# Each load contiguous in memory, and the limit of three loads under way kept for the first six only

**Profile.** How to read it: one execution, slowest core, us unless ns; L and a number is a source line. 1 busy time by engine, 2 the same in 40 slices (tenths; PEclk the granted TensorE clock), 3 DMA queues, 4 the chain that set the end, 5 groups by cost and what they waited for, 6 DMA issues and landing times.

```text
span 128.5 us, 2613 instructions; the slowest of 8 cores (123.8 to 128.5 us)
## 1 busy us (share of the span) xinstructions
PE 110.6 (86%) x771; PEld 98.4 (77%) x771; DVE 91.2 (71%) x174; ACT 59.6 (46%) x107; POOL 41.9 (33%) x93
## 2 busy tenths in 40 slices
PE   4999699949199973999999689899999999996990
PEld 1347599949199962999999689899997877883770
DVE  1268567543858225899999999679976459889782
ACT  4072937559299149994783962543021330300000
POOL 5308763540233304267777520044530200000000
PEclk9999999999959999689999999999999999999998
DMA  2978997879797928885784004000000000000301
GB/s 63 192 254 210 261 242 239 209 218 205 209 287 130 254 55 271 259 221 213 200 257 160 5 3 136 27 5 0 0 0 0 3 0 8 0 0 0 122 0 41
DMA packets 6957, 15.93 MB, mean 124 GB/s; under 512 B 1160, under 2 KB 1696, under 8 KB 6944
## 3 DMA queue, kind: packets, MB, share of 16 engines
q1 hardware_dynamic: 6944, 15.77, 43.8%
HBM read 15.24 MB, written 0.52 MB: 123 GB/s over the span
## 4 chain that ended last, share of the span: by engine, by line
DMA 35%; PE 23%; DVE 17%; issue 12%; ACT 3%; SPq 2%; POOL 2%; DVEq 1%; ACTq 0%; POOLq 0%
DMA x_in<-x_all 22%; DMA adj_in<-adj_shared 10%; PE bank L893 9%; DVE x L724 5%; DMA w_in<-w_exp 3%; PE bank L821 3%; PE bank L822 3%; PE bank L825 2%; PE bank L823 2%; PE bank L826 2%; DVE w_lo L578 2%; DVE xn_lo L530 2%; DVE scratch L569 2%; POOL rstd L398 1%; DVE adj_lo L543 1%
## 5 line engine op out<-in xcount | busy, mean ns | idle before, releaser
L821 PE MATMUL bank<-xn_hi,adj_hi 128*128 128x258 f32 x128 | 38.0, 297 | 9.2 <-DVE xn_lo L530 8.9
L823 PE MATMUL bank<-xn_hi,adj_lo 128*128 128x258 f32 x128 | 37.0, 289 | 0.0
L822 PE MATMUL bank<-xn_lo,adj_hi 128*128 128x256 f32 x128 | 36.8, 287 | 0.0
L821 PEld LDWEIGHTS bank<-xn_hi,adj_hi 128*128 128x128 f32 x128 | 25.0, 195 | 11.0 <-issue 10.9
L825 PE MATMUL bank<-xn_hi,mask 128*128 128x258 f32 x96 | 28.0, 292 | 0.0
L826 PE MATMUL bank<-xn_lo,mask 128*128 128x256 f32 x96 | 27.8, 289 | 0.0
L823 PEld LDWEIGHTS bank<-xn_hi,adj_lo 128*128 128x128 f32 x128 | 25.1, 196 | 0.0
L822 PEld LDWEIGHTS bank<-xn_lo,adj_hi 128*128 128x128 f32 x128 | 25.0, 196 | 0.0
L426 ACT ACTIVATE adj_hi<-adj_in 128x768 fp32r<-128x768 f32 x16 | 13.4, 840 | 21.6 <-DMA adj_in<-adj_shared 21.6
L433 ACT ACTIVATE x_in<-x_in,shift,rstd 128x256 f32<-128x256 f32 x32 | 18.0, 613 | 3.5 <-POOL shift L380 3.5
L826 PEld LDWEIGHTS bank<-xn_lo,mask 128*128 128x128 f32 x96 | 19.1, 199 | 0.0
(11 more groups left out here) (88 smaller groups left out, 138.6 us busy)
## 6 DMA issues: line engine op xcount, KB each, us to landing
adj_in<-adj_shared SPq DMA_DIRECT2D x16, 384.0 KB, 4.9
x_in<-x_all SPq DMA_DIRECT2D x16, 256.0 KB, 4.1
adj_tile<-adj_joined SPq DMA_DIRECT2D x4, 512.0 KB, 5.2
w_in<-w_exp SPq DMA_DIRECT2D x4, 512.0 KB, 5.5
x<-x_own SPq DMA_DIRECT2D x1, 512.0 KB, 6.2
out<-x SPq DMA_DIRECT2D x4, 128.0 KB, 1.9
work<-b_exp SPq DMA_DIRECT2D x3, 8.0 KB
gate_raw<-gate SPq DMA_DIRECT2D x1, 9.0 KB, 3.4
```

Of the source, the lines that this page charges most:

```text
L821: nc.tensor.matmul(agg[g][:, 0:DX], a_hi, x_hi, start=start, stop=False)
L822: nc.tensor.matmul(agg[g][:, 0:D], a_hi, x_lo, start=False, stop=False)
L823: mm = nc.tensor.matmul(agg[g][:, 0:DX], a_lo, x_hi, start=False, stop=stop)
```

**Old kernel.**

| | before |
|---|---|
| time, median of 3 runs | 131.31 us |
| time of the profiled execution | 129.99 us |
| its span, slowest core (all cores) | 128.5 us (123.8 to 128.5) |
| TensorE busy | 110.6 us (86%) |
| VectorE busy | 91.2 us (71%) |
| ScalarE busy | 59.6 us (46%) |
| DMA, read from HBM | 15.24 MB |
| issue to landing, median, x / adjacency piece | 4.1 / 4.9 us |

**Computes.**

```python
def _L0_gnn_ref(cur, incidence_m):
    mask = incidence_m > 0
    head = mask.astype(incidence_m.dtype)
    head = head / jnp.maximum(jnp.sqrt(jnp.sum(head * head, axis=-1, keepdims=True)), EPS)
    inc = incidence_m + head
    edge_fea = inc @ cur
    edge_degree = jnp.sum(inc, axis=-1, keepdims=True)
    return edge_fea / edge_degree

def _L0_ffn_ref(inputs, W_gate, b_gate, W_thr, b_thr, W_exp, b_exp):
    gate_logits = jax.nn.softmax(x @ W_gate + b_gate, axis=-1)
    thresholds = jax.nn.sigmoid(x @ W_thr + b_thr) * MAX_THRESHOLD
    adapted = gate_logits - thresholds
    weights = adapted * (adapted >= 0)
    wsum = jnp.sum(weights, axis=-1, keepdims=True)
    weights = weights / jnp.where(wsum == 0, 1, wsum)
    ex_out = jnp.einsum('td,edf->etf', x, W_exp) + b_exp[:, None, :]
    return jnp.einsum('etf,te->tf', ex_out, weights)

x = x + _L0_gnn_ref(_layernorm(x, axis=-1), adj)          # x: 4096 x 256
x = x + _L0_ffn_ref(_layernorm(x, axis=-1)[None], ...)[0]  # W_exp: 8 x 256 x 256
```

**Modification.** The DRAM inputs get the piece as their first dimension, so that each load reads one contiguous stretch (the host lays them out so). The wait for the landing of the load three before now holds only for the fourth, fifth and sixth load.

```diff
+FIRST_LOADS = 6
...
-    x_all = nc.dram_tensor("x_all", [P, J // ROW_PAIR, D * ROW_PAIR], F32, kind="ExternalInput").ap()
+    x_all = nc.dram_tensor("x_all", [CHUNKS, P, D * ROW_PAIR], F32, kind="ExternalInput").ap()
...
-    adj_shared = nc.dram_tensor("adj_shared", [P, CHUNKS, WIDTH], F32, kind="ExternalInput").ap()
-    adj_joined = nc.dram_tensor("adj_joined", [P, TILES, TILE], F32, kind="ExternalInput").ap()
-    w_exp = nc.dram_tensor("w_exp", [P, DH, E * D], F32, kind="ExternalInput").ap()
+    adj_shared = nc.dram_tensor("adj_shared", [CHUNKS, P, WIDTH], F32, kind="ExternalInput").ap()
+    adj_joined = nc.dram_tensor("adj_joined", [TILES, P, TILE], F32, kind="ExternalInput").ap()
+    w_exp = nc.dram_tensor("w_exp", [W_QUARTERS, P, TILE], F32, kind="ExternalInput").ap()
...
             def load(to, source, landed):
 
-                if len(under_way) >= IN_FLIGHT:
+                if IN_FLIGHT <= len(under_way) < FIRST_LOADS:
                     sp.wait_ge(under_way[-IN_FLIGHT], 16)
                 sp.dma_start(to, source).then_inc(landed, 16)
                 under_way.append(landed)
...
-                load(x_landing(k), x_all[:, k, :], x_landed[k])
+                load(x_landing(k), x_all[k], x_landed[k])
...
-                load(arrived(k), adj_shared[:, k, :], adj_landed[k])
+                load(arrived(k), adj_shared[k], adj_landed[k])
...
-                load(arrived(CHUNKS + i), adj_joined[:, i, :], adj_landed[CHUNKS + i])
+                load(arrived(CHUNKS + i), adj_joined[i], adj_landed[CHUNKS + i])
...
-                load(w_in[:, :], w_quarter(w_exp, q), w_landed[q])
+                load(w_in[:, :], w_exp[q], w_landed[q])
```

More of the change, by code:

```diff
@@ L963, in build_program, with in_pieces @@
     return nc
+def in_pieces(a):
+    return np.ascontiguousarray(a.transpose(1, 0, 2))
 def kernel(x, adj, L0_ffn_W_gate, L0_ffn_b_gate, L0_ffn_W_thr, L0_ffn_b_thr, L0_ffn_W_exp, L0_ffn_b_exp):
@@ L971 @@
     x_all = x.reshape(P, J // ROW_PAIR, ROW_PAIR, D).transpose(0, 1, 3, 2)
-    x_all = np.ascontiguousarray(x_all.reshape(P, J // ROW_PAIR, D * ROW_PAIR))
+    x_all = in_pieces(x_all.reshape(P, CHUNKS, D * ROW_PAIR))
     gate = np.concatenate([np.asarray(L0_ffn_W_gate), np.asarray(L0_ffn_W_thr)], axis=1)
@@ L975 @@
         "x_all": x_all,
-        "w_exp": np.ascontiguousarray(w_exp.reshape(E, DH, P, D).transpose(2, 1, 0, 3).reshape(P, DH, E * D)),
+        "w_exp": in_pieces(w_exp.reshape(E, DH, P, D).transpose(2, 1, 0, 3).reshape(P, W_QUARTERS, TILE)),
         "b_exp": np.asarray(L0_ffn_b_exp),
@@ L987 @@
             "x_own": np.ascontiguousarray(x[own].reshape(P, G, D)),
-            "adj_shared": np.ascontiguousarray(turned[:, :, :SHARED].reshape(P, CHUNKS, WIDTH)),
-            "adj_joined": np.ascontiguousarray(turned[:, :, JOINED].reshape(P, TILES, TILE)),
+            "adj_shared": in_pieces(turned[:, :, :SHARED].reshape(P, CHUNKS, WIDTH)),
+            "adj_joined": in_pieces(turned[:, :, JOINED].reshape(P, TILES, TILE)),
         })
```

**Effect.** New time over old: 0.938, so faster.

The kernel after the change takes 122.77 us (median of 4 runs, 121.96 to 124.22), against 131.02 us for the kernel before beside it (129.6 to 131.91): a ratio of 0.938, 95% interval 0.927 to 0.950, or 8.2 us less.

The account below looks back on a forecast made before the run. The prediction took loads to bound the first 70 us, with SyncE waiting on landings. Of 8.7 us within reach (7.0 idle, 1.7 clock) about 4 would remain after VectorE: 131.3 - 4 = 127.3 us, range 122.5 to 131.5 us.

Parts of the forecast that it names:

- The loads hold the first 70 us: First 70 us: loads are 35% of the last chain; SyncE waits 22.1 us for adjacency landings, DMA engines not full.
- The share rises from 0.8 to 0.9: DMA engines, once the issuing queue is fed: their share was estimated to rise from about 0.8 to 0.9.
- the last shared piece comes 7 us forward: Last shared adjacency piece, near 65 us: the higher DMA share would bring it about 7 us forward.
- VectorE is busy all of 63 to 70 us and sets the pace there: 63 to 70 us: VectorE's copies and subtractions, busy 7.00 us, set the pace; more than half the gain lost.
- the 8.7 us within reach: TensorE before 57 us: 7.0 us idle in three stretches plus 1.7 us of lowered clock; about 4 us remain.
- How much of an earlier load reaches the end: From the earlier last piece, about 7 us forward, only part reaches the end: about 4 us of 8.7.
- TensorE's idle time and its lowered clock: Idle 1.6 us (24 to 30), 2.6 (30 to 35), 2.8 (47 to 51); clock 0.72 from 51 to 57, worth 1.7 us.
- The contiguous sources.: Sources of the loads: the change makes each contiguous, removing no byte and no computation; no size was given.
- The way to slower: Loads sharing the DMA engines: next piece lands later than its 4 to 5 us, TensorE's gaps grow 2 us, 133.5 us.

**Why the prediction was right in its direction and wrong in its size.**

The main cause of the measured 8.2 us: with each load waiting for the landing of the one three before it, the eight cores read at only 215 to 240 GB/s from 15 to 42 us, and with that wait gone, and the strides of the sources out of the way, they read at 305 to 325. With a limit of six loads and contiguous sources the kernel took 122.16 us, as without a limit (122.77 us); with the limit of three left in, it took 128.47 us. The wait is thus worth 5.5 us of the 8.2 once the sources are contiguous. The contiguous sources are worth 2.7 us alone, and 3.5 to 5.0 us once the wait is gone.

- *The loads hold the first 70 us, and the wait for earlier landings leaves the DMA engines unfilled.* Right on the wait: the time that SyncE stood behind adjacency landings went from 22.1 us to 0.4 us. The unfilled engines are only part of it. On the slowest core the DMA share from 15 to 42 us rose from 0.84 to 0.94, a factor of 1.1, and the rate from 215 to 305 GB/s, a factor of 1.4.
- *The share rises from 0.8 to 0.9, and the last shared piece comes 7 us forward.* The share came out near that (0.94) and the 7 us were mis-sized. The issue of the last adjacency piece went from 65.2 us to 52.5 us, 12.7 us forward, each on the slowest core of its run. The estimate scaled the time by the share alone. But the rate per unit of share rose as well: 215 / 0.84 = 256 GB/s before, 305 / 0.94 = 324 GB/s after. The share says how long the engines had something under way and not how much they moved: in the kernel with the wait removed alone, two cores with the same share of 0.99 read at 327 and at 272 GB/s.
- *VectorE is busy all of 63 to 70 us and sets the pace there, so more than half of the 8.7 us within reach is lost to it, and 4 us remain.* This is the term of the sum that failed: 8.2 us came. In the row that it rests on TensorE is busy 7.00 of 7.00 us as well, at the full clock, and from 57 to 70 us it is busy 13.00 of 13.00: nothing was being lost to VectorE there. TensorE's waits for VectorE's subtractions, from 57 to 82 us before and from 51 to 82 us after (us in total, times, longest), are 1.8 us in both:

```profile
PE bank L821 <- DVE xn_lo L530: 1.8, 3, 1.0
...
PE bank L822 <- DVE xn_lo L531: 1.8, 1, 1.8
```

  VectorE's full stretch was a backlog of late loads: its total is 91.2 us in both kernels, but by 57 us it had done 32.4 us of that before and 40.3 us after. Fed earlier, it was 7.8 us further on.
- *How much of an earlier load reaches the end.* Of the 12.7 us by which the last adjacency piece is issued earlier, 12.7 - 8.1 = 4.6 us is not seen at the end. From that issue to the end of the span, before and after (length, busy time of PE first, granted clock, DMA share and GB/s last):

```profile
65.20:128.50 63.30, 55.91 (x371) 50.03 (x370) 50.55 (x114) 18.43 (x45) 13.37 (x19) 0.99 0.11 36
...
52.50:120.40 67.90, 60.78 (x405) 55.36 (x403) 55.49 (x120) 21.10 (x48) 17.12 (x26) 0.97 0.07 23
```

  TensorE has 405 products left where it had 371, 4.9 us more of busy time, and idles 7.1 us where it idled 7.4. So the 4.6 us is TensorE's own work, in part at a lowered clock, and not a wait for VectorE.
- *TensorE's idle time and its lowered clock are what there is to win.* Right in kind, and the 8.7 us so near to the 8.2 that came partly by luck. It was counted as 7.0 us of idle time in three stretches and 1.7 us of clock in a fourth. In those three stretches 7.0 us became 2.5, a gain of 4.5 us; over the whole span the gain was 5.4 us of idle time and 2.7 us of faster work, of which the clock accounts for about 1.8, an estimate from the mean clocks 0.969 before and 0.982 after (0.031 x 128.5 us less 0.018 x 120.4 us). Stretches that the prediction left out, such as 35 to 38 us at a granted clock of 0.52 before, made up for part of what it counted too high.
- *The contiguous sources.* They were named and given no term, without a reason, and that failed too. With them alone the kernel went from 131.13 to 128.47 us. They matter more once the wait is gone: without them, and without the wait, it took 127.93 and 125.71 us in two comparisons, with one core up to 8.7 us behind another; with strides padded by 4 KB, still not contiguous, it took 121.65 us.
- *The way to slower: more loads under way make the next piece land later, and TensorE's gaps grow by 2 us.* Its sum is off: 131.3 + 2 is 133.3 us, not 133.5. Its premise came true, an adjacency piece landed after 9.2 us instead of 4.9, and its conclusion did not: TensorE's idle time fell by 5.4 us. Each load is issued that much earlier, so what counts is the rate at which pieces land.

What stays open: why the rate per unit of DMA share rises with more loads under way; where the other 0.9 us of TensorE's faster work comes from; which of the strides (32, 48 or 16 KB) holds the cores back; and whether the limit for the first six loads does anything, as no kernel without it was tried.

**What to carry to other kernels.**

Read a limit on the loads under way against the issuing queue: where it stands long behind landings (42.9 us of 128.5 here) while the cores read well below the rate that they reach elsewhere (215 to 240 GB/s against 305 to 325), allow more of them. Go by the rate and not by the DMA share. Six loads of 256 to 512 KB were enough here and three were not. Watch all cores at it: when one falls behind at a lower rate, change the stride of the sources by a few KB or lay each load out in one piece. And before a gain is written off to an engine that is busy throughout, look in the same row whether the engine on the critical path idles there: here TensorE did not. An engine that is full late, after having idled earlier, can carry a backlog that goes away when it is fed earlier.

**What the runs showed of the hardware.**

- With contiguous sources in both, more loads under way raised the rate of the eight cores (15 to 42 us): it was 217 to 248 GB/s with three loads under way (the layout changed alone) and 305 to 325 GB/s with the whole change, though the DMA share had already been 0.79 to 0.89. A share of 0.89 was not 89% of what can be moved: the core that had it read at 240 GB/s. The Trainium skill, page "HBM Reference", section "Specifications (TRN2)", puts the share of a core at about 358 GB/s when both cores of a pair stream; the 305 to 325 GB/s measured here lie below that.
- Strides of 16, 32 and 48 KB between the 128 rows of a load did not slow all cores alike: with the wait removed alone two cores read at 327 GB/s and core 5 at 256, and which core was last changed from one execution to the next. With 4 KB more in each stride the eight cores read at 298 to 318 GB/s.
- Issuing a load is not always short on SyncE. On the slowest core of the kernel before it took at most 0.42 us for x and the adjacency pieces, and on that of the changed kernel up to 1.92 us. The issues before and after, with minimum, median and maximum in ns:

```profile
L305 SPq DMA_DIRECT2D x_in<-x_all x16: 327/328/424, 1.1 to 61.6; - x16
L305 SPq DMA_DIRECT2D adj_in<-adj_shared x16: 327/328/420, 1.5 to 65.2; - x16
...
L306 SPq DMA_DIRECT2D x_in<-x_all x16: 327/358/1921, 1.1 to 46.4; - x16
L306 SPq DMA_DIRECT2D adj_in<-adj_shared x16: 327/388/1154, 1.5 to 52.5; - x16
```
